# An edge loop with gathers written out into four buffers, and a table of counts made on ScalarE

**Trace summary.** How to read it: one execution, slowest core, us unless ns; L and a number is a source line. 1 busy time by engine, 2 the same in 40 slices (tenths; PEclk the granted TensorE clock), 3 DMA queues, 4 the chain that set the end, 5 groups by cost and what they waited for, 6 DMA issues and landing times. The chain is left out here.

```text
span 2441.7 us, 36587 instructions
## 1 busy us (share of the span) xinstructions
PE 2038.0 (83%) x11260; PEld 1309.7 (54%) x11261; DVE 1565.6 (64%) x2412; ACT 975.5 (40%) x1878; POOL 776.1 (32%) x708
## 2 busy tenths in 40 slices
PE   4888888888888773999997468899999999990997
PEld 1434444444444572777763233678534678550997
DVE  1279999999999577333337858687656587528011
ACT  3844444444444231455550121666200566310332
POOL 4077676776667101344437100000000000000453
PEclk7979888899888895799998779999999999995998
DMA  3555555555555242478745410310001210212794
GB/s 129 172 138 134 134 136 133 133 135 133 134 136 136 84 95 79 157 270 264 258 136 155 129 50 30 110 35 1 18 24 39 101 38 1 91 63 74 205 280 98
DMA packets 200728, 284.97 MB, mean 117 GB/s; under 512 B 116698, under 2 KB 128677, under 8 KB 196543
## 3 DMA queue, kind: packets, MB, share of 16 engines
q0 software_dynamic: 98272, 142.08, 21.2%
q1 hardware_dynamic: 102367, 141.74, 18.6%
HBM read 233.52 MB, written 49.84 MB: 116 GB/s over the span
## 5 line engine op out<-in xcount | busy, mean ns | idle before, releaser
L556 POOL DMA_INDIRECT z<-node_table,p_srci x320 | 466.0, 1456 | 146.1 <-issue 74.2
L1995 PE MATMUL g_psO<-g_h,g_ring 125*125 125x257 f32 x1600 | 373.2, 388 | 20.2 <-DVE g_ring L2127 10.9
L1995 PEld LDWEIGHTS g_psO<-g_h,g_ring 125*125 125x125 f32 x1600 | 297.2, 190 | 92.8 <-DVE g_stage L2121 26.5
L702 PE MATMUL p_psM<-g_b,p_to 125*32 125x384 f32 x648 | 285.5, 595 | 65.5 <-DVE g_b L618 31.9
L576 ACT ACTIVATE p_w<-p_psW 125x512 f32<-125x512 f32 x320 | 188.7, 590 | 369.1 <-PE p_psW L694 357.5
L694 PE MATMUL p_psW<-e_w,p_hid 64*125 64x512 f32 x640 | 271.6, 661 | 38.9 <-ACT p_w L576 20.8
L618 DVE TENSOR_TENSOR g_b<-p_w,z 125x1536 f32<-125x1536 f32 x160 | 273.5, 1750 | 0.0
L706 PE MATMUL p_psM<-g_b,p_to 125*32 125x256 f32 x648 | 245.0, 466 | 0.0
L705 PE MATMUL p_psM<-g_b,p_to 125*32 125x256 f32 x648 | 236.0, 452 | 0.0
L704 PE MATMUL p_psM<-g_b,p_to 125*32 125x256 f32 x648 | 220.8, 475 | 0.0
L581 ACT ACTIVATE p_of<-e_node_ids,e_rise 125x314 bf16<-125x314 f16 x320 | 177.1, 553 | 6.2 <-PE p_psC L711 4.0
(11 more groups left out here) (353 smaller groups left out, 3750.9 us busy)
## 6 DMA issues: line engine op xcount, KB each, us to landing
p_ring<-in_L_ffn_weights SPq DMA_DIRECT2D x32, 1025.0 KB
slot_rows<-p_y POOLq DMA_DIRECT2D x70, 256.0 KB
p_w1s<-in_L_ffn_w SPq DMA_DIRECT2D x16, 1024.0 KB
g_a<-in_L_ffn_w SPq DMA_DIRECT2D x16, 1024.0 KB
hidden<-g_b SPq DMA_DIRECT2D x40, 250.0 KB, 3.4
p_hid<-hidden SPq DMA_DIRECT2D x160, 62.5 KB
g_rb<-receiver_rows SPq DMA_DIRECT2D x16, 610.4 KB
z<-node_table,p_srci POOLq DMA_INDIRECT x320
```

The source lines that it names most:

```text
L556: pool.indirect_dma_start(s[:, b, c, :, :].rearrange("p k u -> p (k u)"), None, node_table, bass.IndirectOffsetOnAxis(ap=srci[:, b, c:c + ...
L702: nc.tensor.matmul(psM[i][0:32, 0:3 * MUL], a, rows_[:, 0:3, :], start=begin, stop=end)
L1995: last = nc.tensor.matmul(psO[0:P, j, 0:HW], ring[:, i % RING, j * P:(j + 1) * P], h[:, s, hd, :], start=s == 0, stop=s == T - 1)
```

**Timings so far.**

| what | value |
|---|---|
| time, median of 3 runs | 2446.32 us (2446.03 to 2446.92) |
| the profiled execution's own time | 2443.59 us |
| its span | 2441.7 us |
| PE (TensorE matmul) busy | 2038.0 us, 83% |
| DVE (VectorE) busy | 1565.6 us, 64% |
| ACT (ScalarE) busy | 975.5 us, 40% |
| POOL (GpSimd) busy | 776.1 us, 32% |
| granted TensorE clock, mean | 0.897 |

**Computes.**

```python
s0, s1 = x0[sender], x1[sender]                  # gathered rows of the node table
w1, w2, w3, w4 = jnp.split(h @ W_mlp4 / 8.0, 4, axis=-1)      # path weights of each edge
p1 = w1 * s0 * y0
p2 = (w2 * s0)[:, :, None] * y1[:, None, :]
p3 = w3[:, :, None] * s1 * y0[:, None, :]
p4 = w4 * jnp.einsum('eum,em->eu', s1, y1) / SQRT3
msg0 = jax.ops.segment_sum(concat(p1, p4), receiver)
msg1 = jax.ops.segment_sum(concat(p2, p3), receiver)
...
# third layer: a softmax over the edges of each receiver and a sum over them;
# the kernel uses how often each pair (sender, receiver) occurs
```

**Patch.** The gathers of all groups are written out instead of looped, take their indices from `src_rows` itself (no copy to `srci`), and rotate through four buffers `s`; the loops of the other engines now step by four groups. The table `key` is no longer a product of the one-hot table with the quarter on VectorE. Each edge has one place, 32 x quarter + column (pushed out of range when the receiver is in a further window). ScalarE takes the distance of each of 128 places from it, one instruction for each chunk, and one more makes max(0, 1 - distance) of all four. For further windows VectorE compares instead. Some tables move into shared rooms (`w`, `to`, `rise`, `column`, `block_of`, `lg`).

```diff
-                def gather(g, j, b, first):
-                    if not first:
-                        pool.wait_ge(msg_ok, g - 1)
-                    nc.gpsimd.tensor_copy(srci[:, b, :], src_rows[:, bass.ds(g, 1), :].rearrange("p o c -> p (o c)"))\
-                      .then_inc(listed, 1)
-                    pool.wait_ge(listed, g + 1)
-                    pool.sem_inc(gathers_begun, 1)
+                for g in range(G):
+                    if g >= 4:
+                        pool.wait_ge(msg_ok, g - 3)
                     for c in range(C):
-                        pool.indirect_dma_start(s[:, b, c, :, :].rearrange("p k u -> p (k u)"), None, node_table,
-                                                bass.IndirectOffsetOnAxis(ap=srci[:, b, c:c + 1], axis=0))\
-                            .then_inc(gathered[b], 16)
+                        pool.indirect_dma_start(s[:, g % 4, c, :, :].rearrange("p k u -> p (k u)"), None, node_table,
+                                                bass.IndirectOffsetOnAxis(ap=src_rows[:, g, c:c + 1], axis=0))\
+                            .then_inc(gathered[g % 4], 16)
...
                             nc.scalar.activation(of[:, b, c, :], node_ids[:], ACT.Sigmoid, scale=STEEP,
                                                  bias=rise[:, bass.ds(g, 1), c:c + 1].rearrange("p o c -> p (o c)"))\
                                 .then_inc(of_ok, 1)
+                            if not (first and b == 0) and c == 0:
+                                act.wait_ge(key_ok, g)
+                            nc.scalar.activation(away[:, c, :], tables.spots[:], ACT.Abs,
+                                                 bias=tables.spot[:, bass.ds(g, 1), c:c + 1].rearrange("p o c -> p (o c)"))\
+                                .then_inc(away_ok, 1)
+                        act.wait_ge(away_ok, C * (g + 1))
+                        nc.scalar.activation(key[:, b, :, :], away[:], ACT.Relu, scale=-1.0, bias=1.0).then_inc(key_ok, 1)
...
-                def products(g, j, b):
+                def products(g, q, at, b):
                     one_hot(b, each(masked, g).rearrange("p o c -> p (o c)").unsqueeze(2)).then_inc(onehot_ok, 1)
                     v.wait_ge(onehot_ok, g + 1)
                     weight(b, g).then_inc(to_ok, 1)
-                    keys(nc.vector, b, g).then_inc(key_ok, 1)
-                    v.wait_ge(gathered[b], 64 * j + 64)
+                    v.wait_ge(gathered[at], 64 * q + 64)
                     v.wait_ge(w_ok, C * (g + 1))
                     nc.vector.tensor_tensor(msg[:, b, :, 0:8:4, :], w[:, b, :, 0:2, :],
-                                            s[:, b, :, 0:1, :].broadcast_to([P, C, 2, MUL]), ALU.mult)
+                                            s[:, at, :, 0:1, :].broadcast_to([P, C, 2, MUL]), ALU.mult)
...
-                    keys(nc.vector, 2, g).then_inc(to_more, 1)
+                    v.wait_ge(more_spot, n)
+                    nc.vector.tensor_tensor(key[:, 2, :, :], tables.spots[:].unsqueeze(1).broadcast_to([P, C, 4 * WIN]),
+                                            spot_more[:].unsqueeze(2).broadcast_to([P, C, 4 * WIN]), ALU.is_equal)\
+                      .then_inc(to_more, 1)
```

More of the change, by code:

```diff
@@ L73, in queue_semaphores @@
     return {"us_out": sems("us_out0", "us_out1"), "tab_out": sems("tab_out")[0],
-            "h3_out": sems(*[f"h3_out{b}" for b in range(4)]), "senders": sems("senders0", "senders1"),
+            "h3_out": sems(*[f"h3_out{b}" for b in range(4)]), "senders": sems(*[f"senders{b}" for b in range(4)]),
             "chosen": sems(*[f"chosen{b}" for b in range(4)]), "added": sems("rows_added")[0],
@@ L80, with __init__, part @@
 class EdgeTables:
-    def __init__(self, nc, ctx):
+    def __init__(self, nc, ctx, room):
         def sb(name, shape, dt=F32):
             return ctx.enter_context(nc.sbuf_tensor("e_" + name, shape, dt))
+        def part(n):
+            return room[:, n * G * C:(n + 1) * G * C].rearrange("p (g c) -> p g c", c=C)
         self.macc = sb("macc", [128, WINS + 1, SLOTS3])
@@ L96, in __init__ @@
         self.dst_rows = sb("dst_rows", [P, G, C], I32)
[L97 to L100, removed]
+        self.rise = part(0)
+        self.spots = sb("spots", [P, 4 * WIN], FP16)
+        self.quarter = sb("quarter", [P, G, C])
+        self.spot = sb("spot", [P, G, C])
+        self.column = part(1)
+        self.block_of = part(2)
         self.masked = sb("masked", [P, G, C])
@@ L257, in _ @@
                                allow_small_or_imprecise_dtypes=True).then_inc(ids, 1)
+                nc.gpsimd.iota(tables.spots[:], [[1, 4 * WIN]], base=0, channel_multiplier=0,
+                               allow_small_or_imprecise_dtypes=True).then_inc(ids, 1)
                 nc.gpsimd.iota(tables.row_id[:], [[0, 1]], base=0, channel_multiplier=1).then_inc(ids, 1)
@@ L264, in _ @@
                 nc.gpsimd.memset(tables.cacc[:], 0.0).then_inc(ids, 1)
-                pool.wait_ge(ids, 6)
+                pool.wait_ge(ids, 7)
                 for t in range(T):
@@ L314, in _ @@
                 v.wait_ge(all_in, 16 * 5)
-                v.wait_ge(ids, 6)
+                v.wait_ge(ids, 7)
                 n = tick(nc.vector.tensor_copy(sender[:], tables.src_rows[:]))
@@ L322, in _ @@
                 tick.wait(n)
-                for q in range(4):
-                    tick(nc.vector.tensor_scalar(tables.quarter[:, :, :, q], part[:], float(q), None, ALU.is_equal))
+                tick(nc.vector.tensor_scalar(tables.quarter[:], part[:], float(WIN), None, ALU.mult))
                 n = tick(nc.vector.scalar_tensor_tensor(sender[:], part[:], float(CQ), sender[:], ALU.mult, ALU.subtract))
@@ L352, in _ @@
                 tick.wait(n)
-                tick(nc.vector.tensor_tensor(masked[:], masked[:], column[:], ALU.add))
+                n = tick(nc.vector.tensor_tensor(masked[:], masked[:], column[:], ALU.add))
+                tick.wait(n)
+                tick(nc.vector.scalar_tensor_tensor(tables.spot[:], masked[:], -1.0, tables.quarter[:],
+                                                    ALU.mult, ALU.subtract))
                 tick.wait(n_own)
@@ L461, in _, with edges @@
                         node_rows(tiles[1])
-def edges(nc, queue, tables, s_room, msg_room, node_table, hidden):
+def edges(nc, queue, tables, w_room, msg_room, to_room, node_table, hidden):
     ctx = ExitStack()
@@ L482, in edges @@
         hid = sb("hid", [128, 2, 2, P])
-        srci = sb("srci", [P, 2, C], I32)
-        s = s_room.rearrange("p (b c k u) -> p b c k u", b=2, c=C, k=4)
-        w = sb("w", [P, 2, C, 4, MUL])
+        s = sb("s", [P, 4, C, 4, MUL])
+        w = w_room.rearrange("p (b c k u) -> p b c k u", b=2, c=C, k=4)
         msg = msg_room.rearrange("p (b c k u) -> p b c k u", b=2, c=C, k=8)
         onehot = sb("onehot", [P, 3, C, WIN], BF16)
-        to = sb("to", [P, 3, C, 4, WIN])
+        to = to_room.rearrange("p (i c m n) -> p i c m n", i=3, c=C, m=4)
         of = sb("of", [P, 2, C, CS], BF16)
-        key = sb("key", [P, 3, C, 4, WIN], BF16)
+        key = sb("key", [P, 3, C, 4 * WIN], BF16)
+        away = sb("away", [P, C, 4 * WIN])
+        spot_more = sb("spot_more", [P, C])
         psW = [pb(f"psW{i}", [128, 4 * MUL]) for i in range(2)]
@@ L497, in edges @@
         loads_begun = sem("loads_begun")
-        gathers_begun = sem("gathers_begun")
-        listed = sem("listed")
         gathered = queue["senders"]
@@ L505, in edges @@
         onehot_ok = sem("onehot_ok")
+        away_ok = sem("away_ok")
         key_ok = sem("key_ok")
@@ L509, in edges @@
         more_masked = sem("more_masked")
+        more_spot = sem("more_spot")
         more_hot = sem("more_hot")
@@ L517, in edges @@
         flushed_more = sem("flushed_more")
-        LAST = G // 2 - 1
+        LAST = G // 4 - 1
         def loop(eng, body):
[L523 to L526, removed]
+            body(0, 0, 0, True, False)
+            body(1, 0, 1, False, False)
+            with eng.Fori(1, LAST) as q:
+                for h in range(2):
+                    body(2 * q + h, q, h, False, False)
+            body(2 * LAST, LAST, 0, False, False)
+            body(2 * LAST + 1, LAST, 1, False, True)
         def row(eng, g, k, least=0, most=G * WINS):
@@ L533, in _, with load @@
             def _(sp):
-                def load(j, first, last):
+                def load(j, q, h, first, last):
                     for b in range(2):
@@ L547, in _, with body @@
             def _(pool):
-                def gather(g, j, b, first):
-                    if not first:
-                        pool.wait_ge(msg_ok, g - 1)
-                    nc.gpsimd.tensor_copy(srci[:, b, :], src_rows[:, bass.ds(g, 1), :].rearrange("p o c -> p (o c)"))\
-                      .then_inc(listed, 1)
-                    pool.wait_ge(listed, g + 1)
-                    pool.sem_inc(gathers_begun, 1)
-                    for c in range(C):
```

(33 more changed lines are left out.)

**Effect.** Change in run time: -3.7%.

| | before | after |
|---|---|---|
| time, median of 4 runs each | 2446.62 us (2446.03 to 2452.16) | 2357.03 us (2353.57 to 2357.67) |
| ratio | | 0.9626, 95% interval 0.9609 to 0.9643 |
| the profiled execution's own time, its span | 2443.59 us, 2441.7 us | 2357.22 us, 2355.3 us |
| pass of the edge loop (first message products of two groups) | 8.60 us | 7.47 us |

The change takes 89.6 us off. The pass is the mean distance between the starts of the first message product, over the 79 distances between 80 groups: (811.8 - 132.7) / 79 = 8.60 us before, (724.0 - 133.8) / 79 = 7.47 us after. The difference, 1.12 us x 79 = 89 us, is the whole gain; the rest of the kernel came out 2.5 us longer in these two executions, which lie 86.4 us apart.

The account below looks back on a forecast made before the run. The prediction took VectorE to bound the edge loop, TensorE close behind. Savings of 0.61 and 0.21 us, 0.82 us together, were counted as 0.62 us a pass: 80 x 0.62 = 50 us, forecast 2396 us, 2372 to 2424 us in 8 cases of 10.

Parts of the forecast that it names:

- VectorE's product: Edge loop: VectorE loses the 684 ns product that makes the counts' table, about 0.61 us a pass back to back.
- its wait for gathered rows: Edge loop, before VectorE's first message product: 14.9 us of 27.0 us in 72 passes, 0.21 us a pass taken away.
- ScalarE's chain: Edge loop: ScalarE and TensorE take turns over path weight copies; one new ScalarE instruction of 0.31 us joins that chain.
- the discount: Edge loop: saving counted as 0.62 us a pass, not the whole 0.82 us, because ScalarE and TensorE take turns.
- the reading that VectorE alone bounded the kernel before: Edge loop before: VectorE, 92% busy, bounds the 8.67 us pass; TensorE, 86% busy, stands close behind.
- the floor of 7.85 us a pass for VectorE: Edge loop after the change: VectorE's pass without the product and the wait, 8.67 - 0.61 - 0.21 = 7.85 us.
- looks: ScalarE's new edge loop instructions: four at 125x128, 0.31 us or less each, one at 125x512, 0.59 us; 1.8 us.
- The rival in which this chain makes the kernel slower: Edge loop: one 0.31 us ScalarE instruction lengthens TensorE's chain every pass, 25 us more, 2471 us; chance of slower 0.08.
- GpSimd's 6.8 us a pass of gathers: Edge loop, GpSimd without its waits: four gathers of 1.46 us and gaps of 0.23 us, 6.8 us a pass.

**Why the prediction was right in direction and too small in size.**

The forecast saving was 0.61 us for VectorE's product, 0.21 us for its wait for gathered rows, less 0.20 us for ScalarE's chain: 0.62 us a pass, 50 us. Measured were 1.12 us a pass and 89.6 us. The steps that failed are the size of the wait, the discount, and the reading that VectorE alone bounded the kernel before.

**The main cause.** Before the change the pass of the edge loop was set by the ring of the gathered rows: with two buffers it took 16.9 us for two passes, 8.45 us a pass where it was followed (last reader, copy of the indices, four gathers, 4.5 us until the first reader starts, message products), and 8.53 us on average in the run with the old gathers and the table moved, where VectorE waited at its end in every pass. VectorE's own instructions, 8.04 us a pass with the new gathers and the table still on it, came close behind. The change breaks the ring and takes 0.57 us off VectorE's pass, and the second brings next to nothing without the first. With the counts' table moved to ScalarE alone the kernel took 2441.7 us, 6.2 us under the 2448.0 us of the kernel before beside it (ratio 0.9981), and VectorE waited for rows in all 80 passes; with the new gathers alone it took 2404.0 us, 44.0 us under (0.9825); with both 2357.0 us, 89.6 us under the 2446.6 us beside it (0.9626).

**Half right: VectorE bounds the loop, and its lost product is worth 0.61 us a pass.** It bounds the changed kernel (98% busy, no wait ahead of its products in 200 to 760 us), and with the table put back on VectorE the pass grew from 7.47 to 8.04 us. With two buffers instead of four, the passes in which VectorE did not wait took the same 7.47 us. In the kernel before it was 92% busy and did not bound: with the old gathers the same 0.61 us bought 8.60 - 8.53 = 0.07 us, and the time that VectorE spent waiting for rows over the loop rose from 39 to 88 us, by just what it had saved. The forecast added the two parts as if each had a price of its own; alone they gave 6.2 and 44.0 us, together 89.6 us.

**Wrong: the floor of 7.85 us a pass for VectorE.** It was worked out as 8.67 - 0.61 - 0.21, where 0.21 us was the wait that the profile named as one for gathered rows. The saving before any discount was thus 0.82 us; measured it was 1.12 us. Two things were left out. Ahead of the same product VectorE had stood still 27.0 us in 72 passes, 0.37 us a pass, and 11.7 us of it bore the name "issue", a wait for nothing shown; with the gathers alone changed all of it went, so it belonged to the gathers too. Idle time ahead of the product of the one-hot table with the edge's factors went from 15.1 / 73 = 0.21 to 9.8 / 72 = 0.14 us. That makes 0.61 + 0.37 + 0.07 = 1.05 us; the last 0.07 us I cannot assign. The floor also started from a pass taken over a stretch with the filling and the last window in it, 8.67 us for what is 8.60.

**Wrong: the discount for the chain between ScalarE and TensorE, 0.82 us cut to 0.62 us a pass, 16 us in all.** The prediction let one of ScalarE's new instructions for the distances (its "looks") lengthen the turns that ScalarE and TensorE take, and so the pass. The looks do lie between the copies of the path weights, and they are longer than the row of 0.31 us from which they were sized, 0.39 us each. TensorE did wait somewhat more for ScalarE's copies: its weight loads 109.5 us in 200 to 740 us, against 87.9 us before in 200 to 800 us, its matmuls 21.9 against 18.6 us. But VectorE, which sets the pass, waited for a copy once in the whole loop, 0.8 us. Moving the table to ScalarE took 0.57 us off the pass with the new gathers in place, of the 0.61 us of the product, so at most 0.04 us a pass went to the looks, 3 us in all. ScalarE had room: the time for which it stood still ahead of its copies went from 327 us (200 to 840 us) to 111 us (200 to 760 us). The rival in which this chain makes the kernel slower, 2471 us, fell with it.

The Trainium skill, on the page "ScalarE: Activation LUTs", section "What ACT_TABLE_LOAD costs", gives an instruction whose bias is taken for each partition from a tile 280 ns + 0.833 ns an element. An estimate from that page for 128 columns is 387 ns, and the trace's 391 ns agrees. The same page, section "Table sets: the hidden batching unit", says that abs and relu are in every set of functions; the trace agrees, as no table load stands between the sigmoids and the looks of the loop.

**Too simple: GpSimd's 6.8 us a pass of gathers.** The gap of 0.23 us in it was 64.9 us spread over all 284 gathers, but a quarter of them had waited for the copy instead; a gap took 0.30 us. With no copy and no wait for a buffer the gathers took 4 x (1.56 + 0.30) = 7.47 us, the same as VectorE's pass. That is not chance, nor GpSimd's own need: VectorE's products hold the gathers up and keep them in step (the first finding of the last section). With the copy put back in front of four buffers GpSimd's work filled 8.03 us and held the kernel at 2402.0 us, 45 us over the changed one. With two buffers and no copy the ring held it at 2399.3 us. So reading the indices in place and the two further buffers are each worth 0.53 us a pass (8.53 to 8.00, and 8.00 to 7.47), and neither is enough by itself.

**What to carry to other kernels.**

When an engine is 92% busy and waits a little in each pass, follow one buffer around its ring (last reader, refill, landing, first reader) and divide by the number of buffers before pricing a saving on that engine: if the ring is as long as the engine's own pass and holds no slack, the saving turns into a wait, as 0.61 us a pass did here, and the refill has to be changed with it. The index copy ahead of the gathers cost twice here, on the issuing engine and in the ring; reading the indices in place and adding buffers are two remedies for two limits, and here both were needed. Work moved to an engine with half of its time free cost next to nothing here, even between copies that TensorE waits for.

**What was not expected of the hardware.**

**A gather lasts longer beside VectorE's products.** Kernel after, GpSimd and then VectorE in order of time:

```profile
499.84 1.19 POOL L565 DMA_INDIRECT p_s<-node_table,e_src_rows  x1 [0.30 <-issue]
501.34 2.51 POOL L565 DMA_INDIRECT p_s<-node_table,e_src_rows  x1 [0.30 <-issue]
504.15 1.35 POOL L565 DMA_INDIRECT p_s<-node_table,e_src_rows  x1 [0.30 <-issue]
505.81 1.21 POOL L565 DMA_INDIRECT p_s<-node_table,e_src_rows  x1 [0.30 <-issue]
...
499.86 1.23 DVE L619 TENSOR_TENSOR g_b<-z,p_s 125x1024 f32<-125x1024 f32 x1
501.02 3.41 DVE L622 TENSOR_TENSOR g_b<-z,p_s 125x1536 f32<-125x1536 f32 x2
```

The gather at 501.34 us starts 0.32 us into the first long product (1.75 us each) and takes 2.51 us; the one at 504.15 us starts in the last 0.28 us of the second and takes 1.35 us; the others take 1.2 us. The next passes show the same again, at 508.83 and 516.30 us. What counts is whether the product already runs: the gather at 499.84 us began 0.02 us ahead of the product with 1024 elements and took 1.19 us, but in the kernel before one that began 0.63 us after the start of that product took longer:

```profile
519.70 1.23 DVE L615 TENSOR_TENSOR g_b<-p_w,z 125x1024 f32<-125x1024 f32 x1 [0.15 <-issue]
520.33 1.67 POOL L556 DMA_INDIRECT z<-node_table,p_srci  x1 [0.30 <-issue]
```

Worked out from both traces, from the third group on: 386 gathers began while one of VectorE's products of two SBUF tables ran, and 384 of them took 1.20 us plus what was left of that product, less 0.13 us, to within 0.05 us. The 145 that began beside VectorE's additions of the counts, which read one table from PSUM and one from SBUF, took at most 1.22 us. The Trainium skill, page "GPSIMD Engine Reference", section "Key points", says that GpSimd shares its interfaces to SBUF with VectorE and contends with VectorE's instructions that have two inputs in SBUF; the trace agrees. This also accounts for GpSimd's pass being as long as VectorE's: a gather that is held up ends at a fixed time after the product. In the kernel after, the time from a group's fourth gather to its first product stayed at 7.79 to 7.82 us for 71 groups in a row, though neither engine waited there for a buffer or for rows.

**TensorE's clock rose with VectorE's pace.** Two places in the kernel before, the first and last of the eight matmuls of one line for one group and the first two for the next:

```profile
498.58 0.51 PE L702 MATMUL p_psM<-g_b,p_to 125*32 125x384 f32 x1 [0.32 <-DVE g_b L618]
...
500.86 0.49 PE L702 MATMUL p_psM<-g_b,p_to 125*32 125x384 f32 x1
...
507.46 0.82 PE L702 MATMUL p_psM<-g_b,p_to 125*32 125x384 f32 x1 [2.03 <-issue]
508.07 0.85 PE L702 MATMUL p_psM<-g_b,p_to 125*32 125x384 f32 x1
```

After TensorE had stood still for 2.03 us the same matmul took 0.85 instead of 0.49 us: the granted clock was 1.00 (2.4 GHz) from 498.4 to 501 us and 0.50 (1.2 GHz) from 507.4 to 510 us. In the kernel after, no matmul of the same line of the program (L711 there) took more than 0.51 us from 496 to 515 us, and the granted clock of the stretch from 500 to 600 us went from 0.90 to 0.98. This made room for TensorE (busy 92.72% of 7.47 us, 6.93 us a pass, against 85.74% of 8.60 us, 7.37 us, before). With the new gathers alone VectorE ran without a wait, 8.04 us a pass, at a clock of 0.91, so for the step from 8.60 to 8.04 us the faster clock is not the cause. For the step to 7.47 us it was not separated; VectorE's wait for TensorE's sums was as small after (5.4 us in 200 to 760 us) as before (4.5 us in 200 to 840 us).
